# A graph network in one launch: the ring of gathered rows holds eight steps in place of four in the sum and relation rounds, and the flags lie in the barriers' memory

**Trace summary.** The page is one execution under the profiler, slowest core; times in us unless marked ns, Lnnn a source line. Parts: engine busy times, 40 slices in busy tenths (PEclk is TensorE's granted clock), DMA queues, the critical chain, the costliest instruction groups (busy, mean ns, idle before and its releaser), DMA issues. The chain is left out here.

```text
span 9604.0 us, 95420 instructions
## 1 busy us (share of the span) xinstructions
PE 3896.4 (41%) x17635; PEld 2676.5 (28%) x17635; DVE 2403.8 (25%) x4520; ACT 1627.8 (17%) x2961; POOL 5555.3 (58%) x5874
## 2 busy tenths in 40 slices
PE   1212134444454444444111124545545544455454
PEld 1111124444443444442111112222222222222222
DVE  4222234444433444442111121111111111111112
ACT  0000012222222222222000001111111111111111
POOL 6666645555535555553666656666656666566665
PEclk9555555565555656556555556655556565566665
DMA  5555535555544555553222223434434444344443
GB/s 127 127 131 136 129 79 98 99 101 100 98 82 93 99 98 99 100 99 96 51 50 54 51 57 80 86 83 88 88 77 83 86 84 86 79 85 84 86 86 80
DMA packets 2115482, 863.43 MB, mean 90 GB/s; under 512 B 1787190, under 2 KB 1985790, under 8 KB 2108990
## 3 DMA queue, kind: packets, MB, share of 16 engines
q1 hardware_dynamic: 1018190, 416.06, 19.1%
q0 software_dynamic: 187392, 193.93, 12.8%
q10 hardware_dynamic: 909808, 252.48, 12.4%
HBM read 597.49 MB, written 264.22 MB: 90 GB/s over the span
## 5 line engine op out<-in xcount | busy, mean ns | idle before, releaser
L1094 POOL DMA_INDIRECT edges_a<-src_table,idx x4040 | 3828.7, 948 | 2305.7 <-issue 1241.7
L1101 POOL DMA_INDIRECT edges_a<-src_table,idx x1616 | 1526.7, 945 | 1484.3 <-DVE weighted L1719 933.2
L1616 DVE TENSOR_TENSOR_SCAN st<-pen,st,ps 128x512 f32<-128x512 bf16 x300 | 383.9, 1280 | 3201.1 <-remote 2194.2
L1432 PE MATMUL ps<-edges_a,w 128*128 128x512 f32 x606 | 594.4, 1083 | 1324.8 <-issue 1225.4
L1440 PE MATMUL ps<-ident,st 128*128 128x128 f32 (+1 forms) x3636 | 820.1, 375 | 655.6 <-DVE st L1616 414.7
L1440 PEld LDWEIGHTS ps<-ident,st 128*128 128x128 f32 (+1 forms) x3636 | 687.8, 214 | 1010.9 <-issue 946.0
L1358 PE MATMUL ps<-dst_b,win_sb 128*64 128x128 f32 x4848 | 757.8, 374 | 317.4 <-issue 317.0
L1369 PE MATMUL ps<-win_sb 128*128 128x97 f32 x3232 | 698.1, 386 | 180.3 <-DMA win_sb<-dst_table 98.3
L1345 PE MATMUL ps<-ident,edges_a 128*128 128x128 f32 x808 | 217.4, 424 | 1218.7 <-issue 1120.0
L1369 PEld LDWEIGHTS ps<-win_sb 128*128 128x128 f32 x3232 | 646.4, 296 | 207.9 <-issue 131.7
L1172 ACT ACTIVATE dst_b<-sel 128x1024 f32<-128x1024 fp8e4 x303 | 320.1, 1056 | 2259.1 <-issue 1251.7
(11 more groups left out here) (205 smaller groups left out, 3106.4 us busy)
## 6 DMA issues: line engine op xcount, KB each, us to landing
states_sum<-hb ACTq DMA_DIRECT2D x505, 256.0 KB
edges_a<-src_table,idx POOLq DMA_INDIRECT x5656
win_sb<-dst_table SPq DMA_DIRECT2D x1616, 48.5 KB
states_att<-hb ACTq DMA_DIRECT2D x202, 388.0 KB
dst_b<-in_dst_row SPq DMA_DIRECT2D x50, 1024.0 KB
sel<-onehots SPq DMA_DIRECT2D x305, 128.0 KB
win_sb<-dst_table ACTq DMA_DIRECT2D x1212, 32.0 KB
win_sb<-dst_table SPq DMA_DIRECT2D x1212, 32.0 KB
```

The lines of the kernel that those rows point to most:

```text
L1094: pool.indirect_dma_start(rows[:, u, j * D:(j + 1) * D], None, srcs[q.r], bass.IndirectOffsetOnAxis(ap=idx[:, h, at:at + 1], axis=0))\
L1101: pool.indirect_dma_start(xe_a[:, s, j * KA:j * KA + D], None, srcs[q.r], bass.IndirectOffsetOnAxis(ap=idx_a[:, s, j:j + 1], axis=0))\
L1432: nc.tensor.matmul(bank(QUERY, s), w2[:, q.r - 4, :], xe[:, s, :], start=True, stop=True).then_inc(q.lifted.sem, 1)
L1616: nc.vector.tensor_tensor_scan(st[0:w, s % V, :], d0, d1, init, op0, op1).then_inc(q.st_ready.sem, 1)
```

**Timings so far.**

- median of three runs: 9596.23 us (9590.54 to 9603.70)
- the profiled execution's own time: 9605.9 us
- its span: 9604.0 us
- GpSimd (POOL) busy: 5555.3 us, 58%
- TensorE (PE) busy: 3896.4 us, 41%
- VectorE (DVE) busy: 2403.8 us, 25%
- ScalarE (ACT) busy: 1627.8 us, 17%
- gathers of the paired rounds, L1094: x4040, 945 ns at the median
- sum round's gathers: 64.7 us to about 1240 us
- relation round's gathers: about 4700 us to 5870 us
- granted clock of TensorE over the span: 0.586

**Task.**

```python
def _L0_gnn_ref(x, edge_index):                 # the sum round
    from_, to_ = (edge_index[0], edge_index[1])
    deg = jax.ops.segment_sum(jnp.ones_like(to_, dtype=x.dtype), to_, num_segments=n)
    deg_inv = jnp.where(deg > 0, 1.0 / jnp.sqrt(deg), 0.0)
    norm = deg_inv[from_] * deg_inv[to_]
    return jax.ops.segment_sum(norm[:, None] * x[from_], to_, num_segments=n)
...
def _L2_gnn_ref(h, weight, norm, src, dst, rel_type):   # the relation round
    transformed = jnp.einsum('nd,rdo->nro', h, weight)
    msg = transformed[src, rel_type] * norm
    return jax.nn.relu(jax.ops.segment_sum(msg, dst, num_segments=n_nodes))
...
x = _layernorm(x + _L0_gnn_ref(x, edge_index), axis=-1)
x = _layernorm(x + _L1_gnn_ref(x, edge_index, edge_attr_32, ...), axis=-1)
x = _layernorm(x + _L2_gnn_ref(x, L2_gnn_weight, edge_weight1, src, dst, edge_type_16), axis=-1)
x = _layernorm(x + _L3_gnn_ref(x, edge_index, ...), axis=-1)
```

**Modification.** In the sum and relation rounds `rows` spans the whole of `edges_a`, eight slots of 512 columns, and the gathers of step c wait until step c-8 is turned. There is a semaphore `rows_ready` for each of the eight slots. The flags (`near`), which lay in the upper half of `edges_a`, now lie in `pen`, the memory in which the max rounds keep their barriers (`bar`). The max rounds keep their ring of four, and the rings of indices, flags, scans and copied states are as they were.

```diff
--- before.py
+++ after.py
@@ -158,7 +158,7 @@
 
         idx = sb("idx", [P, 2, U * 2 * TC], i32)
         edges_a = sb("edges_a", [P, 2 * U * EC])
-        rows = edges_a[:, 0:U * EC].rearrange("p (u f) -> p u f", u=U)
+        rows = edges_a[:, 0:2 * U * EC].rearrange("p (u f) -> p u f", u=2 * U)
         xe = edges_a[:, U * EC:2 * U * EC].rearrange("p (u f) -> p u f", u=U)
         xe_a = edges_a[:, 0:UA * TC * KA].rearrange("p (u f) -> p u f", u=UA)
         idx_a = idx[:, 0, :].rearrange("p (u t) -> p u t", t=TC)
@@ -176,9 +176,8 @@
         sel_a = sel[:, :, :].rearrange("p u e -> p (u e)")[:, 0:UA * EC].rearrange("p (u e) -> p u e", u=UA)
         sel_f = dst_b[:, :, :].rearrange("p u e -> p (u e)").bitcast(f32).rearrange("p (u e) -> p u e", u=U)
         tile_same = sb("tile_same", [P, TB, P], f8)
-        near = edges_a[:, U * EC:U * EC + U * EC // 2].bitcast(f8)\
-            .rearrange("p (u e) -> p u e", u=2 * U)
         pen = sb("pen", [P, V, EC])
+        near = pen[:, :, :].rearrange("p v e -> p (v e)").bitcast(f8).rearrange("p (u e) -> p u e", u=2 * U)
         tile_dst = pen[:, :, :].rearrange("p v e -> p (v e)")[:, 0:TB * P].bitcast(i32).rearrange("p (b e) -> p b e", b=TB)
         tile_prev = sb("tile_prev", [P, TB, P], i32)
         bar = pen[:, :, :].rearrange("p v e -> p (v e)").bitcast(bf16).rearrange("p (u e) -> p u e", u=U)
@@ -357,8 +356,8 @@
                     self.near_ready = shared("near_ready", 16 * NG)
                     self.near_out = shared("near_out", NG)
                 else:
-                    each = 2 if kind in PAIRED else 1
-                    self.rows_ready = [shared(f"rows_ready_{s_}", 64 * each * len(range(s_, C_, U))) for s_ in range(U)]
+                    self.ring = U if kind == MAX else 2 * U
+                    self.rows_ready = [shared(f"rows_ready_{s_}", 128 * len(range(s_, C_, self.ring))) for s_ in range(self.ring)]
                 if kind == MAX:
                     self.in_ready = [shared(f"in_ready_{s_}", 16 * 2 * TC * len(range(s_, C_, U))) for s_ in range(U)]
                     self.bars_ready = [shared(f"bars_ready_{s_}", 16 * len(range(s_, C_, U))) for s_ in range(U)]
@@ -1087,13 +1086,13 @@
             for q in rounds:
                 def gather(c, s, n):
 
-                    h, u = s // U, s % U
-                    wait(pool, *sources_stored(q), (q.idx_ready, 2 * n + h + 1), (q.turned, c - U + 1))
+                    h, u, v = s // U, s % U, s % q.ring
+                    wait(pool, *sources_stored(q), (q.idx_ready, 2 * n + h + 1), (q.turned, c - q.ring + 1))
                     for j in range(2 * TC):
                         at = u * 2 * TC + j
-                        pool.indirect_dma_start(rows[:, u, j * D:(j + 1) * D], None, srcs[q.r],
+                        pool.indirect_dma_start(rows[:, v, j * D:(j + 1) * D], None, srcs[q.r],
                                                 bass.IndirectOffsetOnAxis(ap=idx[:, h, at:at + 1], axis=0))\
-                            .then_inc(q.rows_ready[u].sem, 16)
+                            .then_inc(q.rows_ready[v].sem, 16)
                 def gather_att(c, s, n):
 
                     wait(pool, *sources_stored(q), (q.idx_ready, n * NS + s // GC + 1), (q.weighted, c - UA + 1))
@@ -1338,11 +1337,9 @@
 
                 def turn(c, s, n):
 
-                    v = s % U
-                    wait(pe, (q.weighted, c + 1) if k == REL else (q.rows_ready[v], 128 * (2 * n + s // U + 1)),
-                         (q.st_ready, c - V + 1))
+                    wait(pe, (q.weighted, c + 1) if k == REL else (q.rows_ready[s], 128 * (n + 1)), (q.st_ready, c - V + 1))
                     for j in range(TC):
-                        last = nc.tensor.matmul(bank(TURNED, s)[:, j * P:(j + 1) * P], rows[:, v, j * P:(j + 1) * P],
+                        last = nc.tensor.matmul(bank(TURNED, s)[:, j * P:(j + 1) * P], rows[:, s, j * P:(j + 1) * P],
                                                 ident[:, :], is_transpose=True, start=True, stop=True)
                     last.then_inc(q.turned.sem, 1)
 
@@ -1631,9 +1628,9 @@
                         make_onehots(c, s, n)
                     if k == REL:
 
-                        wait(dve, (q.rows_ready[s % U], 128 * (2 * n + s // U + 1)))
+                        wait(dve, (q.rows_ready[s], 128 * (n + 1)))
                         for h in range(2):
-                            half = rows[:, s % U, :].rearrange("p (j h f) -> p j h f", h=2, f=D)[:, :, h, :]
+                            half = rows[:, s, :].rearrange("p (j h f) -> p j h f", h=2, f=D)[:, :, h, :]
                             last = nc.vector.tensor_tensor(half, half,
                                                            wgt_sb[:, tiles(c, h)].unsqueeze(2).to_broadcast([P, TC, D]),
                                                            ALU.mult)
```

**After the run.** The edit cost 0.62% of the run time.

The changed kernel is slower: 9656.69 us against 9599.07 us (medians of eight runs each), a ratio of 1.0062 with a 95% interval of 1.0051 to 1.0073. The profiled execution took 9655.2 us, its span is 9652.4 us. Forecast were 9406 us and a faster kernel; the time lies outside the range of 9270 to 9590 us. It is 37 us above the 9620 us of the prediction's strongest way to the other side.

What follows compares the result with a forecast made beforehand. GpSimd's gathers were taken to set the pace in the sum and relation rounds, with some 310 us at stake; about 60% was to go: 9596 - 190 = 9406 us, range 9270 to 9590 us.

Steps and rivals of the forecast that it cites:

- strongest way to the other side: Sum and relation rounds: GpSimd waits longer, for idx instead of the ring, and longer backlogs drain; about 9620 us, slower 0.08.
- GpSimd sets the pace at 1.25 us a gather: Sum and relation rounds: eight gathers take 10.0 us a step, about 1010 us a round, with about 141 us waits on top.
- GpSimd's waits are at most 9.2 us each: Sum and relation rounds: one stall is at most 9.2 us, lead grows 10 to 40 us, so most should fit.
- 310 us are at stake: Sum and relation rounds: waits of 141.6 and 141.3 us, with about 35 us of issue excess and idx.
- about 60% of them go: Sum and relation rounds: estimated share of the 310 us removed, between half and all, giving 190 us less.
- 20 us a step: Sum and relation rounds: scans between stalls come every 20 us, half GpSimd's pace, so a deeper ring postpones the stall.

**Why the prediction was wrong.**

The change let GpSimd's gathers of the sum and relation rounds run up to eight steps ahead of TensorE's transposes in place of four. A pause is what lies between the starts of two gathers beyond the usual 1.25 us. The main cause of the loss: the sum of GpSimd's pauses in these rounds is not made by the ring's depth, so it didn't shrink, and the deeper ring moved the pauses to a dearer place. The wait that now ends last is the one for the index copy of the next four steps, and that copy stands in ScalarE's queue behind the copy of older running sums. Pauses grew from 147.9 to 182.6 us in the sum round and from 125.5 to 145.8 us in the relation round, 55.0 us in all, against a loss of 57.6 us. Two runs show the cause from both sides. With the lead cut back to four and everything else left as changed, the kernel took 9602.4 us, a ratio of 1.0001 to the one before. With the index copies moved out of the way and the lead left at eight, the pauses were 143.6 and 124.1 us, as before.

Two things make the place dearer. With four steps of lead the relation round's gathers start again 0.76 us (median of 21) behind TensorE's last completion; with eight steps the path leads through a state copy and the index copy and takes 2.03 us (median of 12). As 29 pauses have become 12, that is only about 7 of the round's added 20.3 us, an estimate: 12 times 2.03 us less 29 times 0.76 us, each less the 0.3 us that lie between any two gathers. The other 13 us are longer waits for the completions themselves. Behind the last gather of each of the 12 pauses three or four more completions came before the index copy could run, the last of them at the median 10.0 us after it; in the kernel before most pauses ended with the first or second. In the sum round ScalarE's side work stands ahead of the index copy as well: in one pause, of 525.87 to 538.78 us, 3.6 us passed from the first state copy behind the wait to the index copy, where it took 1.7 us in the relation round's pause of 5314.66 to 5327.49.

Point by point:

- *GpSimd sets the pace at 1.25 us a gather, and pauses come on top.* Right. The 808 gathers of a round are 1008 us of the 1136 to 1195 us from its first to its last, in every kernel that makes all of them.
- *GpSimd's waits are at most 9.2 us each and the lead grows by 10 us or more, so most of them fit in.* Wrong, and this is the step that failed. It takes the waits for jitter around a mean that fits. But the stage behind was slower than the gathers all through the stretches between the pauses: scans 20 us apart behind steps gathered in 10 us. A buffer between a faster and a slower stage only fills later. Three leads show it: a lead of three steps gave pauses of 146.5 and 123.9 us, four gave 147.9 and 125.5, and eight without the index wait 143.6 and 124.1. The time with three steps was 0.9991 of the kernel before (0.9977 to 1.0005).
- *310 us are at stake, and about 60% of them go.* The 310 us were too many: the relation round's share was read over a stretch that reaches 248 us past its last gather, into the first max round, and the pauses of the two rounds are 273.4 us. The 60% was an estimate between half and all, not worked out from the 20 us a step that the prediction names. Nothing of the pauses went, and 55.0 us were added, where 190 us were to go.
- *The strongest way to the other side: the stage behind keeps its 20 us a step until GpSimd stops, and GpSimd then waits longer, for the indices in place of the ring; about 9620 us, chance 0.08.* The wait is the one that came, but the 9620 us priced something else: the longer wait was put at nothing, and 26 us stood for a backlog that drains behind each round's last gather. That drain did not grow. From the last gather's end to the last scan it took 14.5 us before and 15.1 after in the sum round, 20.5 and 13.0 in the relation round, and the loss lay in the wait, with 55.0 us. That this way's time came out nearer than the forecast is partly luck. The prediction had the facts for the wait, 20 us against 10 us a step and the index copy behind the state copy.

What the 20 us a step are: TensorE's completions. The rows show four transposes as 1.08 us, but the semaphore behind them rises up to 19.2 us after the row's end while GpSimd gathers without a break, with one completion of a group every 10.5 to 11.9 us. With no gathers behind the eighth step the scan started right behind the transposes and a step took 3.2 us, at the same granted clock of 0.50. So the lateness needs GpSimd's gathers. It outlasts them, though: in a pause of the changed kernel the last gather ended at 5314.66 us and the last packet of any DMA at 5315.80, but the completions behind the one at 5317.64 came only at 5324.66, 5324.72 and 5324.78. Nor can all of it be the transposing: three groups signalled within 0.12 us, where four transposes alone take 0.85 us between two signals in a prompt stretch. At least there the work had been done before it was signalled.

The Trainium skill, page SBUF — State Buffer, section Who interferes with whom, gives TensorE read ports of its own and says that DMA doesn't contend with compute engines. By that alone the gathers would leave the transposes alone; here the relation round's step goes from 3.2 to 11.3 us with them (1144.8 us by 101 in the kernel before), over the gathers' own 10.0 us, and the measurement decides. Through which part of the chip the gathers and the completions meet, and why the sum of the pauses hardly depends on the lead, no run shows.

What stays open is how. The sum of the pauses is close to fixed for a round of 101 steps: it hardly moved with half the gathers (155.1 and 133.0 us, in a kernel that has the index wait too), with twice TensorE's signals (154.5 and 121.4), or with the state store in 2 KB pieces in place of 256 B (150.7 and 124.8), and rose by 13.0 and 10.8 us with twice the transposes. That it is the price of TensorE's signals was a guess of this study, and fell: 404 more of them should have cost about 240 us and the time was 1.0012 of the kernel before. Why a fixed sum is left, nothing here tells.

**What to carry to other kernels.**

Before a ring is made deeper, compare the pace of the two sides in the stretches between the waits, not the length of the waits: if the consumer is slower there, the depth changes where the producer waits and nothing else, and one run with a shallower ring shows it for the price of one constant. Look also at which wait takes over when the old one is lifted; a wait that ends through a longer path (here index copy behind state copy, 2.03 us against 0.76 us) makes the change a loss. And read a TensorE row together with the start of what waits for it: the row's own length is no proof that the result was there.

**What the runs showed of the hardware.**

Transposes of 128 x 128 f32 whose rows say 1.08 us for four completed a group in 10.5 to 11.9 us while gathers by GpSimd ran with hardly a break, the first and the fourth of one group 6.3 us apart, and caught up 6 to 10 us after GpSimd had stopped (5377.46 to 5383.74 in one pause, 5314.66 to 5324.66 in another, with no DMA at work for over 8 us of the latter). Without gathers they were prompt. Beside gathers, and with no wait for indices, the two rounds took the gathers' own time and 144 to 155 and 121 to 126 us more; the index wait raised that by 34.7 and 20.3 us and twice the transposes by 13.0 and 10.8 us. Nearly halving the gathers left 155.1 and 133.0 us of pauses, and only the run without gathers behind the eighth step did away with them.
